# One transfer per block instead of 8 or 32 in a transformer layer's feed-forward stages

## The edit

The scratch `scr_hq` gets the layout of the SBUF tile: per block, 128 partitions with one contiguous row of 32 KB. The store and the load of a block become one DMA each of 4 MB, in place of 32 of 128 KB. The slab of `w1` is fetched by one DMA of 1 MB with a three-dimensional pattern (pieces of 1 KB on both sides, as before), in place of 8 of 128 KB. The waits count one transfer in place of 8 and 32.

```diff
-    scr_hq = nc.dram_tensor("scr_hq", [NC_H, 128, NSEQ * N], BF16).ap()
+    scr_hq = nc.dram_tensor("scr_hq", [8, 128, NC_H * 512], BF16).ap()
...
-                    for ic in range(NC_D):
-                        par.inc(q.dma_start(
-                            out=w1tb[:, HID * buf + 512 * ic: HID * buf + 512 * (ic + 1)],
-                            in_=scr_w1t[ic, :, 512 * hb:512 * (hb + 1)]))
+                    par.inc(q.dma_start(
+                        out=w1tb[:, HID * buf:HID * (buf + 1)]
+                        .rearrange("p (i c) -> p i c", c=512),
+                        in_=scr_w1t[:, :, 512 * hb:512 * (hb + 1)]
+                        .rearrange("i p c -> p i c")))
...
-                        q.wait_ge(par.h, 16 * (base + 8 * (hb // 2 + 1)))
+                        q.wait_ge(par.h, 16 * (base + hb // 2 + 1))
...
-                for hc in range(NC_H):
-                    dO.inc(q.dma_start(out=scr_hq[hc, :, 512 * bl:512 * (bl + 1)],
-                                       in_=hqfm[:, 512 * hc:512 * (hc + 1)]))
+                dO.inc(q.dma_start(out=scr_hq[bl], in_=hqfm[:]))
...
-                for hc in range(NC_H):
-                    dI.inc(q.dma_start(out=hqin[:, 512 * hc:512 * (hc + 1)],
-                                       in_=scr_hq[hc, :, 512 * bl:512 * (bl + 1)]))
+                dI.inc(q.dma_start(out=hqin[:], in_=scr_hq[bl]))
...
-                    q.wait_ge(dI.h, 16 * (bi + NC_H))
+                    q.wait_ge(dI.h, 16 * (bi + 1))
```

## What the kernel has to compute

```python
def _quant_act(x):
    scale = 127.0 / jnp.clip(jnp.max(jnp.abs(x), axis=-1, keepdims=True), EPS, None)
    xq = jnp.clip(jnp.round(x * scale), -128.0, 127.0) / scale
    return x + jax.lax.stop_gradient(xq - x)
def _bitlinear(x, w):
    return jnp.einsum('bsi,oi->bso', _quant_act(x), _quant_weight(w))
h = jax.nn.gelu(_bitlinear(x, w1), approximate=False)    # 1024 -> 4096
return _bitlinear(h, w2)                                 # 4096 -> 1024
```

## Baseline

| what | before |
|---|---|
| time, median of 2 runs | 8556.38 us (8543.52 to 8569.25) |
| profiled execution | 8555.1 us |
| its span, slowest core (core 4) | 8553.6 us |
| PE busy | 3740.7 us (44%) |
| DVE busy | 3257.1 us (38%) |
| ACT busy | 1946.0 us (23%) |
| moved over the span | 374.89 MB, mean 44 GB/s |
| PE idle before the matmuls of L1148 / of L1291 | 186.8 us / 317.6 us |
| chain that ended last, DMA / SyncE's issues | 6% / 4% |

### Its profile

One profiled execution on the slowest core, in us unless ns is written; L12 is line 12 of the kernel. 1 busy time (PEld: TensorE's weight loads), 2 busy tenths in 40 slices (PEclk: granted clock), 3 DMA queues, 4 the chain that ended last, 5 costly groups with the idle time before them and its releaser, 6 DMA issues.

```text
span 8553.6 us, 46466 instructions; the slowest of 8 cores (8489.5 to 8553.6 us)
## 1 busy us (share of the span) xinstructions
PE 3740.7 (44%) x13188; PEld 1413.0 (17%) x13312; DVE 3257.1 (38%) x4015; ACT 1946.0 (23%) x2197; POOL 0.2 (0%) x4
## 2 busy tenths in 40 slices
PE   4315265666664165566665300333322233035545
PEld 0000121122221121122221100111111111012222
DVE  0340413233331313233332277656566665720000
ACT  1102220454552220355552111100000000001111
POOL 0000000000000000000000000000000000000000
PEclk8657575677776585677776555666655666568778
DMA  5233100000001200000000100111111111221221
GB/s 159 88 107 119 50 0 0 5 9 9 8 9 43 71 5 0 4 8 9 8 9 29 63 30 32 47 59 59 59 49 44 44 40 59 84 77 49 69 79 57
DMA packets 204260, 374.89 MB, mean 44 GB/s; under 512 B 24345, under 2 KB 155806, under 8 KB 199922
## 3 DMA queue, kind: packets, MB, share of 16 engines
q1 hardware_dynamic: 204018, 371.92, 13.9%
HBM read 296.07 MB, written 75.76 MB: 43 GB/s over the span
## 4 chain that ended last, share of the span: by engine, by line
DVE 34%; PE 34%; ACT 14%; issue 7%; DMA 6%; SPq 4%; DVEq 1%; ACTq 0%
ACT pslab L786 8%; PE ps_F L1291 6%; DVE rlrow L830 5%; PE ps_F L1148 5%; PE pss L274 4%; PE ps_S L812 2%; PE ps_W L900 2%; PE ps_qn L760 2%; PE ps_FM L798 2%; DVE htile L1195 2%; DVE hflt L1196 2%; DVE hqtm L1198 2%; PE ps_mu L618 2%; DVE colmisc L1179 2%; PE ps_rs L622 2%
## 5 line engine op out<-in xcount | busy, mean ns | idle before, releaser
L786 ACT ACTIVATE pslab<-ps_S 128x1024 bf16<-128x1024 f32 x1024 | 979.6, 1022 | 277.7 <-PE ps_S L812 275.7
L830 DVE RECIPROCAL rlrow<-ps_FM 1x512 f32<-1x512 f32 x128 | 429.0, 3352 | 1158.2 <-PE ps_FM L798 1151.2
L812 PE MATMUL ps_S<-qt,kt 65*128 65x512 bf16 x2048 | 713.6, 440 | 158.0 <-ACT pslab L786 122.5
L798 PE MATMUL ps_FM<-pslab,vaug 128*65 128x512 bf16 x2048 | 684.5, 422 | 170.3 <-DVE aostg L834 148.0
L1291 PE MATMUL ps_F<-hqin,w2tb 128*128 128x512 bf16 x2002 | 483.9, 400 | 317.6 <-DMA hqin<-scr_hq 294.5
L1208 PE MATMUL ps_trH<-s_idb,hqtm 128*128 128x128 bf16 x1024 | 129.4, 305 | 1101.3 <-DVE colmisc L1201 1000.1
L274 PE MATMUL pss<-wab,s_onescolf 128*1 128x512 f32 x512 | 312.0, 760 | 565.0 <-ACT wab L254 427.1
L1148 PE MATMUL ps_F<-w1tb,yi_fm 128*128 128x512 bf16 x2000 | 455.2, 387 | 186.8 <-DMA w1tb<-scr_w1t 182.4
L1172 ACT ACT_TABLE_LOAD x32 | 41.1, 1283 | 1589.1 <-DVE htile L1161 1588.7
L760 PE MATMUL ps_qn<-qsq,s_bo 128*65 128x512 f32 x256 | 233.5, 1013 | 373.3 <-DVE qt L768 323.4
L1301 ACT ACT_TABLE_LOAD x64 | 82.1, 1283 | 1240.4 <-PE ps_F L1291 1240.4
(11 more groups left out here) (186 smaller groups left out, 4549.1 us busy)
## 6 DMA issues: line engine op xcount, KB each, us to landing
w1tb<-scr_w1t SPq DMA_DIRECT2D x512, 128.0 KB, 2.5
wst<-w1t SPq DMA_DIRECT2D x24, 2048.0 KB, 9.8
wst<-w2t SPq DMA_DIRECT2D x96, 512.0 KB, 3.7
xstage<-x SPq DMA_DIRECT2D x64, 512.0 KB, 3.8
scr_hq<-hqfm SPq DMA_DIRECT2D x256, 128.0 KB, 2.1
hqin<-scr_hq SPq DMA_DIRECT2D x256, 128.0 KB
rlb<-scr_rl SPq DMA_DIRECT2D x64, 256.0 KB, 3.8
scr_x<-x2asm SPq DMA_DIRECT2D x32, 512.0 KB, 2.9
```

Of the source, the lines that this page charges most:

```text
L786: sE.inc(q.activation(out=pslab[:, 1024 * (gl % 4):1024 * (gl % 4 + 1)], in_=psS[kt % 2][:], func=AF.Exp))
L798: ins = q.matmul(out=psFM[:, 512 * s:512 * (s + 1)], lhsT=vaug[:, 1040 * g + 65 * j: 1040 * g + 65 * (j + 1)], rhs=pslab[:, 1024 * (gl % 4 ...
L812: ins = q.matmul(out=psS[kt % 2][:, 512 * s:512 * (s + 1)], lhsT=kt65[:, N * g + 128 * kt: N * g + 128 * (kt + 1)], rhs=qt65[hb][:, 1024 * ...
L830: VS(q, q.reciprocal(out=rlrow[0:1, 1024 * ph + 512 * s:1024 * ph + 512 * (s + 1)], in_=psFM[64:65, 512 * s:512 * (s + 1)]))
```

## Forecast, written ahead of the run

PE was taken to wait on block stores and hqin loads. Savings of 27 us by extrapolation, or 45 us if long rows queue better, led to 40 us off 8556.4 us: 8516 us, range 8480 to 8556 us.

## Measured

The kernel now needs 1.1% less time.

| what | before | after |
|---|---|---|
| time, median | 8549.26 us (8539.46 to 8569.25, 8 runs) | 8454.34 us (8436.71 to 8477.92, 9 runs) |
| ratio, 95% interval | | 0.9891 [0.9877, 0.9905] |
| profiled execution | 8555.1 us | 8456.9 us |
| span, slowest core | 8553.6 us (core 4) | 8455.3 us (core 6) |
| PE / DVE / ACT busy | 3740.7 / 3257.1 / 1946.0 us | 3759.9 / 3257.1 / 1946.0 us |

The kernel is 95 us faster. The engines did the same work; PE's 19 us more go with matmul records that are missing from the trace of before (13188 of 13312).

A forecast was written before the change was run, and what follows sets the result against it.

The forecast's parts named there:

- What bounds the kernel there: PE stands still at first-stage block boundaries for the store (23.6 us) and in the second stage for hqin's load (19.9 us).
- The price of 4 MB: Store or load of a block: 4.1 us per further MB, so 17.9 us for 4 MB; saves 27 us over all events.
- If the queue runs somewhat better on long rows: At the block stores and hqin loads, long rows might bring the saving to 3 us per event, 45 us over 15 events.
- The issues were already fast enough for 4 MB in 15.6 us, about 270 GB/s: At a first-stage boundary, SyncE's store issues take 15.6 us for 4 MB; the change removes issue time, not bytes.
- The merged slab of w1 changes nothing: Inside a block, one 1 MB piece lands in about 5.7 us, hidden under 7 us of matmuls: no change.
- The slab behind the store: At first-stage boundaries the weight load queues behind the store at once; 5 MB take 22 us, saving 1.6 us at each of 7.
- The other side: One 4 MB transfer runs at half rate, 15 events some 14 us longer each, 8765 us; chance 0.04 of over 2% slower.

## Afterwards

### Why the prediction was right in direction and wrong in size

The main cause of the measured gain: at each of 16 points where an engine stands still for a transfer of 4 MB (15 times PE, once DVE at the end of the first stage), the old kernel had the DMA engines paced by SyncE's 32 issues (0.49 us each, 267 GB/s, engines 0.8 to 0.9 busy), and had them move pieces of 1 KB. One transfer with rows of 32 KB removes both limits: a load moved at 255 GB/s before and at 404 GB/s after, residual rows counted in. With the transfer merged but the pieces left at 1 KB the kernel took 0.9928 of the time before; with the rows as well, 0.9891.

- **What bounds the kernel there: right.** It named PE's standstill for the store and for the load of hqin as the place where the change acts, with 23.6 and 19.9 us each. The two profiles give 96 us saved in such events against 94.9 us in the times. It counted 15 of them; the last store, behind which the weights of the second stage wait, is a sixteenth and gave 6 us.

- **The price of 4 MB: the step that failed.** It took 9.8 us for 2 MB and 3.7 us for 512 KB, the medians of such loads in the profile before, so 4.1 us for a further MB, 17.9 us for 4 MB and 22 us for 5 MB. Measured: 4 MB of store with nothing behind it land in 12.6 us, 13.8 us pass from a load's issue to PE, and 16.9 us for store and slab together (5 MB). The median of 9.8 us was too high a price for 2 MB. It mixes loads that queued (in the profile before, those issued 0.4 us behind a store of 1 MB landed in 12.7 us in the median, the second of a pair in up to 15.9 us) with loads that had nothing of their own core ahead. But the queue is not all of it: on the profiled core even the latter mostly took 9.1 to 10.4 us, 8.0 us at the least, where the same loads on cores 1 and 2 of the same run took 7.9 to 8.5 us. What slowed them on the one core stays open. By the 8.0 us, 4 MB would have been 13.7 us ((8.0 - 3.7) / 1.5 = 2.9 us per MB; 3.7 us is the median for 512 KB), close to the measured. The Trainium skill has a fit in "DMA: Bandwidth & Descriptors", in the section on the anatomy of one DMA, for the GpSimd path: about 2.0 us and bytes over 436 GB/s. It would give 11.6 us for 4 MB, an estimate from that page; the store's 12.6 us here, issued by SyncE, is 1.0 us above it.

- **"If the queue runs somewhat better on long rows": named, and sized too small.** The prediction allowed 3 us per event for everything. Merged transfers with 1 KB pieces saved 2.9 us per boundary (23.4 to 20.5) and 4.1 us per load (19.4 to 15.3); long rows saved 3.6 and 1.5 us more. A 4 MB block that was dense in DRAM but moved in 1 KB pieces took 20.3 and 15.6 us, so it is the piece, not the address pattern.

- **"The issues were already fast enough for 4 MB in 15.6 us, about 270 GB/s": the number is right, the reading was not.** The rate was the issuer's, and it was taken as near the engines' own. With every second piece issued by ScalarE, all else as before, a boundary took 19.1 us in place of 23.4, with a DMA share of 1.01 at 322 GB/s. The DMA share in the same stretches of the kernel before (0.78 to 0.90) showed the gap already. The Trainium skill says in "Perfetto Trace Analysis", section "DMA Optimizations", that larger transfers help and that, where generating the descriptors is the bottleneck, a balance over the issuing engines may; both are seen here, the second in the first stage alone.

- **The merged slab of w1 changes nothing: right.** With it alone the kernel took 0.9999 [0.9983, 1.0015] of the time before, and with all but it 0.9882 [0.9842, 0.9923]. The slab hides under some 7 us of matmuls in a block.

- **The slab behind the store: right, and small.** Holding it back until the store had landed made a boundary 18.4 us in place of 16.9 (18.7 in place of 16.4 over all cores); the kernel's time doesn't resolve it.

- **The other side (one transfer spread worse over the engines, 8765 us): didn't happen.** The share was 1.00 over whole stores and loads with the single transfer.

What stays open: how large the pieces must be, and on which side of the transfer, since only 1 KB and 32 KB were run, each on both sides. A hint is in the loads after: the residual rows that move beside them in pieces of 4 KB kept an engine busy for 181 ns on average, 45 ns per KB, between the 50 ns of a piece of 1 KB and the 41 ns per KB of a row of 32 KB.

### What to carry to other kernels

Where an engine stands still for a transfer, divide bytes per issue by the issue's time: if that rate equals what the queue moves, the issuer is the limit, whatever the DMA engines could do, and a DMA share below 1 in that stretch says the same. Then merge the transfer, and choose the scratch layout so that each partition's row is one long piece on both sides; the two gains add. Price a large transfer from rows in which nothing is queued ahead of it, not from the median of all, and look at the same rows on other cores.

An engine's idle time in front of a transfer isn't all the transfer's. At the second-stage boundary shown after the change PE was idle for 36.12 us, but its load was issued only 22.7 us into that, because SyncE first finished the outputs of the block before in program order. These 22.7 us (23.8 us at the one before) the change left as they were; no run here moves the whole load ahead of them.

### What the runs showed of the hardware that was not expected

- With nothing large queued ahead, the time of an issue hardly grew with the pieces in it: 0.33 us for 128 rows of 32 KB, and 0.36 us for 4096 pieces of 1 KB. Behind a full queue it did grow: with the store and the first slab queued, the issue of the second slab held SyncE for up to 10.3 us. It cost nothing here, since PE needs that slab only later.
- A row of 32 KB moved as one packet, a piece of 1 KB as another. Over a whole load, residual rows counted in, full DMA engines moved 351 GB/s with pieces of 1 KB and 404 GB/s with rows of 32 KB. A store of 4 MB took 13.5 us from its first packet to its last with pieces of 1 KB (311 GB/s), and with rows of 32 KB 12.3 us (342 GB/s) with the slab queued behind it and 10.7 us (392 GB/s) with nothing behind it, each the median of eight on the profiled core. The slab's own packets start only when the last rows of the store move; why its presence slows the store isn't shown.
- Two issuers didn't double the pace: each took 0.69 us per issue in place of 0.49, together 0.35 us per 128 KB, at a DMA share of 1.01. They ran against the engines, not against each other's instructions, as far as this share can tell.
